# Expert weights carried behind the scattered rows and applied to the experts' results

**Profiler page.** One profiled execution on the slowest core, in us unless ns is written; L12 is line 12 of the kernel. 1 busy time (PEld: TensorE's weight loads), 2 busy tenths in 40 slices (PEclk: granted clock), 3 DMA queues, 4 the chain that ended last, 5 costly groups with the idle time before them and its releaser, 6 DMA issues. The chain is left out here.

```text
span 895.7 us, 22501 instructions
## 1 busy us (share of the span) xinstructions
PE 828.4 (92%) x8495; PEld 688.8 (77%) x8495; DVE 670.5 (75%) x1871; ACT 591.1 (66%) x1798; POOL 398.2 (44%) x358
## 2 busy tenths in 40 slices
PE   8899999999999999999999999999999988599375
PEld 7787888888788878887888788878887768477163
DVE  4786566887888788878887888788878748377055
ACT  3588667866786678677967796779677741045342
POOL 3644332366336633663457346724672442146300
PEclk9799999999999999999999999999999999899699
DMA  8812030204020301120001000100020379592485
GB/s 308 278 42 72 1 95 2 72 21 127 15 67 30 78 21 53 46 59 2 2 4 27 1 2 4 27 2 2 3 27 2 128 210 326 132 269 72 170 305 205
DMA packets 51403, 74.11 MB, mean 83 GB/s; under 512 B 10675, under 2 KB 43811, under 8 KB 51168
## 3 DMA queue, kind: packets, MB, share of 16 engines
q1 hardware_dynamic: 38400, 61.69, 21.1%
q10 hardware_dynamic: 7088, 6.88, 3.8%
q0 software_dynamic: 5808, 4.09, 1.6%
HBM read 50.49 MB, written 34.66 MB: 95 GB/s over the span
## 5 line engine op out<-in xcount | busy, mean ns | idle before, releaser
L660 ACT ACTIVATE probs<-sc,neg_max 128x256 f32<-128x256 f32 x512 | 236.6, 492 | 6.1 <-DVE neg_max L812 5.5
L604 ACT ACTIVATE probs_t<-tb 128x512 f32<-128x512 f32 x256 | 139.6, 594 | 101.6 <-PE tb L1345 100.3
L518 POOL TENSOR_TENSOR rope_a<-rope_a,rope_b 128x512 f32<-128x512 f32 x80 | 103.1, 1289 | 224.0 <-DVE rope_b L799 224.0
L805 DVE TENSOR_REDUCE row_max<-sc 128x4 f32<-128x1024 f32 x128 | 156.0, 1219 | 35.3 <-PE sc L1333 35.3
L1345 PE MATMUL tb<-ident,probs 128*128 128x128 f32 x1024 | 139.2, 277 | 9.5 <-issue 5.5
L1345 PEld LDWEIGHTS tb<-ident,probs 128*128 128x128 f32 x1024 | 111.9, 141 | 22.5 <-issue 13.7
L1359 PE MATMUL tb<-probs_t,v 128*64 128x256 f32 x1024 | 124.6, 385 | 0.0
L1382 PE MATMUL op<-wo,heads_t 128*128 128x256 f32 x512 | 122.2, 382 | 0.8 <-DVE heads_t L835 0.8
L205 POOL TENSOR_TENSOR q_t<-rope_a,q_t 128x512 fp32r<-128x512 f32 x64 | 82.7, 1292 | 89.4 <-ACT q_t L637 89.3
L660 ACT ACTIVATION_READ_ACCUMULATOR probs<-sc,neg_max 128x1 f32 x512 | 115.5, 226 | 0.0
L1333 PE MATMUL sc<-k_t,q_t 32*128 32x256 f32 x3072 | 110.8, 289 | 0.0
(11 more groups left out here) (207 smaller groups left out, 1436.5 us busy)
## 6 DMA issues: line engine op xcount, KB each, us to landing
expert_rows_out<-zero SPq DMA_DIRECT2D x8, 1536.0 KB, 6.5
w_gate_up<-in_w_gate_up SPq DMA_DIRECT2D x16, 768.0 KB, 9.8
gathered<-expert_rows_out SPq DMA_DIRECT2D x8, 1536.0 KB, 8.6
w_down<-in_w_down SPq DMA_DIRECT2D x16, 384.0 KB, 12.6
expert_rows_in<-zero SPq DMA_DIRECT2D x1, 3264.0 KB, 12.9
mod_b<-modulation ACTq DMA_DIRECT2D x8, 384.0 KB, 6.5
rows<-expert_rows_in SPq DMA_DIRECT2D x13, 192.0 KB, 9.0
w_raw<-in_wqkv SPq DMA_DIRECT2D x8, 256.0 KB, 8.4
```

Of the source, the lines that this page charges most:

```text
L518: nc.gpsimd.tensor_tensor(rope_a[:, job.par], rope_a[:, job.par], rope_b[:, job.par], ALU.add).then_inc(roped, 1)
L604: nc.scalar.activation(dst, tb[bank][:, :], ACT.Copy).then_inc(drained[bank], 1)
L660: nc.scalar.activation(probs[:, par, i, h], sc[:, h, i], ACT.Exp, bias=neg_max[:, par, i, h:h + 1], accum_out=row_sum[:, par, i, h:h + 1]) ...
L805: nc.vector.tensor_reduce(row_max[:, par, :, heads].rearrange("p i h -> p h i"), sc[:, heads], AX.X, ALU.max)\
```

**Old kernel.**

| what | us |
|---|---|
| time, median of 3 runs | 899.43 (898.33 to 900.26) |
| profiled execution, its own time | 897.51 |
| span of the profile | 895.7 |
| busy in the span: TensorE, VectorE, ScalarE, GpSimd | 828.4, 670.5, 591.1, 398.2 |
| starts: last batch's own norm and routing; experts' first matmul; last stage's first gather | 738.02, 775.70, 841.38 |
| TensorE idle before the last stage's matmuls | 24.0, of it 18.7 for the gathers, 3.0 for the diagonals |

**Task.**

```python
# per token: scores of 64 experts; 4 of 8 groups are kept, then the 6 best experts
topk_w = take_along_axis(scores, topk_ids)
topk_w = topk_w / sum(topk_w) * 2.5
# each expert has CAP slots, filled in token order; what comes later is dropped (valid)
h = silu(einsum('ech,ehf->ecf', buf, w_gate)) * einsum('ech,ehf->ecf', buf, w_up)
out = einsum('ecf,efh->ech', h, w_down)
gathered = out[se, minimum(pos, CAP - 1)] * valid
y = segment_sum(gathered * w, tok)        # weighted sum of a token's 6 results
x = x + gb * (y + shared)
```

**Modification.** A scattered row is now followed by two tails of 48 values, one for even and one for odd experts: the slots, the token's number, and the token's weights for the 32 experts of that parity. The weights are computed between the choice of experts and the slots, and the match of keys to slots (twelve operations a batch) is gone. The second block reads its slots' tails, of the parity that fits the slot, into a tile that VectorE zeroes at the block's start; ScalarE's copy of an expert's results out of PSUM becomes two, each scaled by the weight in the column of that expert pair, and GpSimd waits for each half. The last stage adds plain sums: the identity in place of the scaled diagonals on TensorE, and one addition for each of ranks 4 and 5 on VectorE.

```diff
@@ -40,7 +40,9 @@
 SLOTS = E * CAP
-ROW = M + 16
+META = 16
+TAIL = META + E // 2
+ROW = M + 2 * TAIL
 ROUTE_SCALE = 2.5
...
@@ -579,7 +579,6 @@
                     weights_lo(u)
-                nc.gpsimd.memset(early["meta"][:], 0.0)
@@ -1044,6 +1043,10 @@
+            def tails(fb):
+
+                return h2[:, fb % 2, :, M:].rearrange("p i (q z) -> p i q z", q=2)
+
             def route_index(fb, part):
@@ -1055,24 +1058,26 @@
                     pick(nc.vector.tensor_copy(scatter_index[:], kmiss[:]),
-                         nc.vector.tensor_copy(h2[:, fb % 2, :, M:M + 8], ktop[:]),
-                         nc.vector.tensor_copy(h2[:, fb % 2, :, M + 8], k["token"][:, fb * NT:(fb + 1) * NT]))
+                         nc.vector.tensor_copy(tails(fb)[:, :, :, 0:8], ktop[:].unsqueeze(2).to_broadcast((P, NT, 2, 8))),
+                         nc.vector.tensor_copy(tails(fb)[:, :, :, 8],
+                                               k["token"][:, fb * NT:(fb + 1) * NT].unsqueeze(2).to_broadcast((P, NT, 2))))
                     pick.ready()
                     dve.sem_inc(index_done, 1)
-            def route_weights(fb, part):
+            def route_weights(fb):
+
+                if fb > 1:
+                    dve.wait_ge(scattered, 16 * NT * K * (fb - 1))
+                pick(nc.vector.tensor_tensor(weight[:], sg[:, :, 0:E], sel[:], ALU.mult))
                 pick.ready()
-                if part == 0:
-                    pick(nc.vector.tensor_tensor(weight[:], sg[:, :, 0:E], sel[:], ALU.mult))
-                elif part == 1:
-                    pick(nc.vector.tensor_reduce(wsum[:], weight[:], AX.X, ALU.add))
-                elif part == 2:
-                    pick(nc.vector.reciprocal(wsum[:], wsum[:]))
-                elif part == 3:
-                    pick(nc.vector.scalar_tensor_tensor(weight[:], weight[:], ROUTE_SCALE,
-                                                        wsum[:].unsqueeze(2).to_broadcast((P, NT, E)), ALU.mult, ALU.mult))
-                else:
-                    pick(nc.vector.tensor_tensor(weight[:], weight[:], valid[:], ALU.mult))
+                pick(nc.vector.tensor_reduce(wsum[:], weight[:], AX.X, ALU.add))
+                pick.ready()
+                pick(nc.vector.reciprocal(wsum[:], wsum[:]))
+                pick.ready()
+                pick(*[nc.vector.scalar_tensor_tensor(tails(fb)[:, :, q, META:],
+                                                      weight[:].rearrange("p i (e q) -> p q i e", q=2)[:, q], ROUTE_SCALE,
+                                                      wsum[:].unsqueeze(2).to_broadcast((P, NT, E // 2)),
+                                                      ALU.mult, ALU.mult) for q in range(2)])
@@ -1088,13 +1093,6 @@
-            def route_match(fb, i):
-
-                pick.ready()
-                pick(*[nc.vector.scalar_tensor_tensor(match[:, j], key[:, i], ktop[:, i, j:j + 1], weight[:, i],
-                                                      ALU.is_equal, ALU.mult,
-                                                      accum_out=k["slot_weight"][:, fb * NT + i, j:j + 1]) for j in range(K)])
-
             def shared_out(fb):
@@ -1113,8 +1111,6 @@
                     norm2_shift(fb)
-                if l == 2 and fb > 0:
-                    route_match(fb - 1, 1)
@@ -1145,17 +1141,13 @@
                 if l == 5:
+                    route_weights(fb)
                     route_slots(fb, 0)
                     shared_out(fb)
                     for part in range(1, 3):
                         route_slots(fb, part)
                     for part in range(3):
                         route_index(fb, part)
-                if l == 6:
-                    for part in range(5):
-                        route_weights(fb, part)
-                if l == 1 and fb > 0:
-                    route_match(fb - 1, 0)
                 if l == 3:
@@ -1229,8 +1221,6 @@
                 norm2_shift(fb)
-                for i in two:
-                    route_match(fb - 1, i)
                 norm2_modulate(dve, fb)
@@ -1247,10 +1238,6 @@
                 shared_act(dve, fb)
-                for part in range(5):
-                    route_weights(fb, part)
-                for i in two:
-                    route_match(fb, i)
                 shared_out(fb)
@@ -1575,8 +1562,8 @@
-def experts(nc, t, w, early, x, ident, slot_weight, xbuf, ybuf, mod_dram):
-    held, rows, meta = w["held"], early["rows"], early["meta"]
+def experts(nc, t, w, early, x, ident, xbuf, ybuf, mod_dram):
+    held, rows = w["held"], early["rows"]
     with ExitStack() as c:
...
@@ -1597,6 +1583,7 @@
+        meta = sb("meta", [P, E // 2, TAIL])
         own_slot = sb("own_slot", [P, E // 2])
...
@@ -1627,9 +1614,10 @@
                 load_rows(sp, early, xbuf, a)
+            sp.wait_ge(meta_zeroed, 1)
             for q in range(2):
                 sp.dma_start(meta[q * PAIR_ROWS:q * PAIR_ROWS + CAP],
-                             xbuf.rearrange("(e two s) m -> two s e m", two=2, s=CAP)[q, :, :, M:]).then_inc(early["meta_in"], 16)
+                             xbuf.rearrange("(e two s) m -> two s e m", two=2, s=CAP)[q, :, :, M + q * TAIL:M + (q + 1) * TAIL]).then_inc(early["meta_in"], 16)
             sp.dma_start(own_slot[:], t["own_slot"]).then_inc(small_in, 16)
@@ -1697,7 +1685,7 @@
                 if a > 1:
-                    pe.wait_ge(out_done, a - 1)
+                    pe.wait_ge(out_done, CHUNK // 2 * (a - 1))
                 for pair in range(CHUNK // 2):
@@ -1722,14 +1710,13 @@
                 pe.wait_ge(gathered_in[s % GATHERS], 16 * (s // GATHERS + 1))
-                pe.wait_ge(diag_done, s + 1)
                 if s < 2:
                     pe.wait_ge(hid_done, NCHUNK - 1 + s)
                 else:
                     pe.wait_ge(result_done, s - 1)
                 for n in range(NT):
                     for j in range(RANKS_PE):
-                        last = nc.tensor.matmul(bank[:, n * M:(n + 1) * M], diag[:, s % 2, n, j], gathered[:, s % GATHERS, n, j],
+                        last = nc.tensor.matmul(bank[:, n * M:(n + 1) * M], ident[:], gathered[:, s % GATHERS, n, j],
                                                 start=(j == 0), stop=(j == RANKS_PE - 1))
@@ -1760,8 +1747,12 @@
                     act.wait_ge(placed[a % OUTS], 32 * (a // OUTS))
-                nc.scalar.activation(out_rows[:, a % OUTS].rearrange("s p m -> s (p m)"), pd[a % 2][:], ACT.Copy)\
-                    .then_inc(out_done, 1)
+                if a == 0:
+                    act.wait_ge(early["meta_in"], 32)
+                for pair in range(CHUNK // 2):
+                    at = a * (CHUNK // 2) + pair
+                    nc.scalar.activation(out_rows[:, a % OUTS, pair], pd[a % 2][:, pair * M:(pair + 1) * M], ACT.Copy,
+                                         scale=meta[:, at, META + at:META + at + 1]).then_inc(out_done, 1)
@@ -1778,24 +1769,15 @@
             result_at = t["out"].rearrange("(t p) m -> p t m", p=P)
-            for s in range(B + 1):
-                if s < B:
-                    if s > 1:
-                        act.wait_ge(summed, s - 1)
-                    for n in range(NT):
-                        for j in range(RANKS_PE):
-                            last = nc.scalar.activation(diag[:, s % 2, n, j], ident[:], ACT.Copy,
-                                                        scale=slot_weight[:, ORDER[s] * NT + n, j:j + 1])
-                    last.then_inc(diag_done, 1)
-                if s > 0:
-                    b = ORDER[s - 1]
-                    act.wait_ge(result_done, s)
-                    act.dma_start(result_at[:, b * NT:(b + 1) * NT], result[:, (s - 1) % 2]).then_inc(written[(s - 1) % 2], 16)
+            for s, b in enumerate(ORDER):
+                act.wait_ge(result_done, s + 1)
+                act.dma_start(result_at[:, b * NT:(b + 1) * NT], result[:, s % 2]).then_inc(written[s % 2], 16)
             for i in range(2):
                 act.wait_ge(written[i], 16 * B // 2)
         @block.vector
         def _(dve):
+            nc.vector.memset(meta[:], 0.0).then_inc(meta_zeroed, 1)
             nc.vector.memset(rows_t[:, :, :, CS:], 0.0).then_inc(padded, 1)
@@ -1845,12 +1827,9 @@
                 for j in range(RANKS_PE, K):
-                    for n in range(NT):
-                        so_far = pg[par][:, n * M:(n + 1) * M] if j == RANKS_PE else total[:, par, n]
-                        nc.vector.scalar_tensor_tensor(total[:, par, n], gathered[:, g, n, j],
-                                                       slot_weight[:, b * NT + n, j:j + 1], so_far,
-                                                       ALU.mult, ALU.add).then_inc(combine_step, 1)
-                    steps += NT
+                    so_far = pg[par][:].rearrange("p (n m) -> p n m", n=NT) if j == RANKS_PE else total[:, par]
```

(17 more changed lines are left out.)

**Estimate beforehand.** TensorE was taken to bound the seven earlier batches. At the end, -2.6 - 0.2 + 0.7 + 0.2 gave about -1.9 us, and VectorE's relief perhaps 0.5 us more: 897.0 us, between 894.2 and 899.4.

**Effect.** Run time went up by 0.85%.

| what | before | after |
|---|---|---|
| time, median of 4 runs, us | 899.64 (898.33 to 900.26) | 907.34 (905.57 to 908.34) |
| span of the profile, us | 895.7 | 903.6 |
| VectorE busy in the span, us | 670.5 | 633.1 |
| ScalarE busy in the span, us | 591.1 | 576.1 |

The ratio is 1.0085, with a 95% interval of 1.0066 to 1.0105: the kernel is slower by 7.7 us, although VectorE and ScalarE work less.

What follows compares the result with a forecast made beforehand.

Steps and rivals of the forecast that it cites:

- That TensorE bounds the loop and VectorE's work beside it matters little: Seven earlier batches: TensorE sets the pace and VectorE's match runs beside it, so removing its twelve small operations returns little.
- The size of the weights' operations: Last batch's routing: the weights come between the choice of experts and the slots, some 1.4 us of work.
- That the dropped match returns little: Match of keys to slots: hidden beside TensorE in the earlier batches, and hidden ahead of the last batch's scores.
- VectorE's relief: Earlier batches: less VectorE work may give 0.5 us more, beyond the sum of about -1.9 us.
- The last batch's indices 0.6 us later, longer rows 0.1 us: End of routing: the scatter's indices come about 0.6 us later, all that follows waits; longer rows may add 0.1 us.
- The experts' memset, +0.2 us: Experts' start: zeroing the slots' tails ahead of the small memset that the first products wait for costs an estimated +0.2 us.
- The halves of the last results: End of the expert loop: with ScalarE's eviction split, the first half of the last results can leave earlier, -0.2 us.
- The combine, -2.6 us: Last stage: no wait for scaled diagonals, VectorE's stages 0.37 us less per pair; about 2.1 us at fifth result, 2.6 at last.
- The way to the other side: Gathers starting earlier collide and lose all that was saved; late scatter and longer rows cost 2 us: 901.4 us; slower 0.10.

**Why the prediction was wrong.**

The prediction forecast 897.0 us; the kernel took 907.34 us, 0.85% more than before. The main cause is where VectorE's five operations for the tokens' weights stand in the loop: with them moved one step earlier, and nothing else changed, the kernel took 898.23 us, 0.9992 of the time of before, and the loop's loss fell from 5.5 to 0.2 us. Of the some 8 us between the two kernels these 5.3 us are shown to be the move's; 2.1 us more lie in the combine, at another granted clock.

- **That TensorE bounds the loop and VectorE's work beside it matters little: the step that failed.** It was read from averages, TensorE busy in 9 tenths or more of the loop's slices. That TensorE bounded the kernel before is true, but in the step where the slots are computed VectorE was busy 11.44 of 12.0 us beside it, and the next row maxima wait for VectorE. The prediction priced the weights for the last batch alone, as 0.6 us, and left out that the diff moves them in the seven earlier batches too, out of a later step into the full one. There they cost 0.6 to 1.1 us in six of them, 5.5 us in all. With them behind the shared expert's eviction instead of ahead of it the loop lost 11.9 us and the kernel took 913.8 us; in the kernel before, with four of its weight operations moved to the same place, the loop lost 3.2 us; with the weights left out of the changed kernel's loop it lost at most 0.1 us.
- **The size of the weights' operations.** 1.4 us was near where GpSimd was idle: in the last batch they took 1.12 us, 0.36 us of it the pair that writes them. In the loop the pair took 1.92 us, from 373.20 to 375.12 us, and ended when GpSimd's operation ended at 375.03 us. The Trainium skill (SBUF — State Buffer, section "Who interferes with whom") states that a VectorE instruction with two inputs in SBUF contends with a GpSimd instruction that reads SBUF. The trace agrees with it here. This did not set the loss: VectorE was held by GpSimd for some 3.6 us of this step before and 3.7 us after (an estimate from the excess of the held operations over their undisturbed times), and in the kernel with the weights behind the eviction the pair took 0.36 us and the loop lost more.
- **That the dropped match returns little.** Right: without weights in the loop the lag did not shrink by more than 0.1 us in any batch, with the match gone from all of them. The 0.5 us that the sum added for VectorE's relief did not come.
- **The last batch's indices 0.6 us later, longer rows 0.1 us.** The indices were right (0.5 us). The longer rows were mis-sized: from the last scatter's issue to the load of rows 4.78 us passed instead of 3.63, and in the kernel before with long rows alone 7.45 us.
- **The experts' memset, +0.2 us.** It took 1.34 us and set the first products back by 0.4 us more than the rows; but up to the last chunk the experts lost 1.9 us, with the granted clock at 0.64 in their first 13 us instead of 0.81. Of it 1.3 us is the second set of products (2.84 us instead of 1.53). That is not shown to be the change's: the set took 2.83 us also in the kernel before with its weights moved early, whose experts are unchanged, and 1.52 us in two variants of the changed kernel. The halves of the last results left 0.1 us earlier, and the last of them landed in 2.35 us instead of 3.26: 1.1 us came back there, where 0.2 us was forecast.
- **The combine, -2.6 us.** The mechanism was right: the diagonals' wait is gone and VectorE's stages take 0.70 us. The size was not: the forecast's own terms, 1.28 us and three times 0.37 us along the chain, make 2.4 us. The stage from the first gather to the last result fell by 1.2 us only, since TensorE was busy 35.24 us with the same 128 matmuls instead of 31.27, at a granted clock of 0.79 instead of 0.89. In the run with the weights one step earlier the clock was 0.88, and the same code took 3.3 us less than before. What sets this clock was not tried.
- **The way to the other side** that was named, gathers that collide, did not happen: those on the chain took 6.2 to 6.9 us instead of 6.3 to 9.1.

One microsecond was lost ahead of the loop, at the kernel's start, 0.8 us of it in one small VectorE operation that took 0.95 us instead of 0.17 beside GpSimd's. Putting a memset back that GpSimd no longer runs there did not return it (the operation took 1.58 us), and why the two meet stays open.

**What to carry to other kernels.**

An engine that is 75% busy on average, as VectorE was here, can be full in one step of a loop, so operations moved within a loop have to be priced by the gaps of the step that they leave and of the one that they enter. Where one moved chain of work takes the time of a whole change, look for an earlier step with room before giving up on the change: here it returned 5.3 us in the loop, and the kernel took 898.2 us instead of 907.3. And a short VectorE operation can last as long as the GpSimd operation beside it (1.26 us instead of 0.18), but a step's price is the sum: here a moved operation was held where others were held before, and the step lost about what the moved work takes undisturbed.

**What the hardware showed.**

- TensorE's combine, the same 128 matmuls, ran at a granted clock of 0.78 or 0.79 in three of the five profiles with plain sums and at 0.88 in two; in all three with diagonals it was 0.89. At the upper of its two levels, 2.4 GHz, a set of 16 took about 3.7 us; the set of 6.62 us had a granted clock of 0.56, so it ran mostly at the lower, 1.2 GHz. The idle time just ahead of a set does not decide it: after 3.15 us of waiting for a gather a set took 3.72 us with the weights one step earlier, and one of 6.68 us followed the same 3.15 us with the memset put back. What decides between the two was not tried.
- The landing of the last scatter with rows of 1,408 bytes varied by 2.8 us between six profiles (4.7 to 7.5 us from its issue to the load of rows); with 1,088 bytes, in two, it was 3.6 and 4.0 us.
- A memset of 128 x 1536 values took VectorE 1.34 us.
- Small VectorE operations of 0.17 or 0.18 us took 1.20 to 1.30 us beside GpSimd's of 1.28 us, and ended with them. In the step where the slots are computed VectorE was held so for some 3.6 of 12 us in the kernel before (an estimate: the excess of that step's long operations over their undisturbed times).
